# A recurrent layer with a gated MLP: recurrence and gate computed one block late, a low-rank product made earlier, normalising moved to ScalarE

## Chip, cores and metric

One Trainium2 chip, all 8 NeuronCores. The batch of 16 sequences is split, two to a core; each core works on its own 8192 rows of 1024 features and nothing is exchanged. The metric is device time in microseconds (us) of the slowest core. In this text PE is TensorE (matmul), DVE is VectorE, ACT is ScalarE, POOL is GpSimd, SP is SyncE, which issues the weight DMAs.

## What is computed

Cut to what matters (a LayerNorm, an RWKV recurrence, an MLP with quantised weights and low-rank additions, and a gate):

```python
xn = layernorm(x)                                   # over 1024 features
xk, xv, xr = [xn * m + shift(xn) * (1 - m) for m in (mix_k, mix_v, mix_r)]
k, v, r = xk @ Wk.T, xv @ Wv.T, xr @ Wr.T
# over time t, per channel, with running sums p, q and running maximum o:
y = (A * p + Bc * v) / (A * q + Bc)                 # A, Bc: exponentials against the maximum
s = (sigmoid(r) * y) @ Wo.T
h = gelu(xn @ Wq_fc.T + b_fc + 2 * (xn @ A_fc.T) @ B_fc.T)        # 4096 wide
h = h @ Wq_proj.T + b_proj + 2 * (h @ A_proj.T) @ B_proj.T        # 1024 wide
out = x + s * silu(h)
```

Wq is W rounded to 8 bits with one scale for the whole matrix. A_fc and A_proj have rank 16.

## The kernel before

Everything is written out by hand: each engine has one list of instructions in the order in which the code emits them, and waits on semaphores where an operand, a buffer or a PSUM bank is not ready. An engine never passes a waiting instruction. So the order of the calls in the main loop is the order of work on each engine.

A first part (some 370 us) loads the weights, quantises them and stores them as bf16 in scratch. Then the rows go through in 16 chunks of 512 time steps. Features lie on the 128 partitions, so a [1024 x 512] matrix is 8 tiles of 128x512. Loop step j (0 to 16) does the attention part of chunk j and the projection part of chunk j-1:

- **Blocks b = 0 to 7.** PE makes K, V, R of block b (8 matmuls each, helper mm8, line 389), then for chunk j-1 the output product So (8 matmuls on rw) and the projection Gp (32 matmuls on hh, plus one with the low-rank intermediate mid2, line 641). In block 0, PE also makes M2 (32 matmuls, line 626), from which ACT makes mid2 (line 629). That is 65 matmuls of 512 columns a block.
- **wkv_front (lines 494 to 506):** DVE runs a max-add scan over K (opq) and a subtraction (dd); ACT makes three exponentials of dd (ex). **wkv_gate (511):** ACT makes the exponential er of R.
- **wkv_scan (522 to 543):** nine DVE operations on ex, V, er: a clamp (522), two products with V (524, 525), two scans (531, 533), four more (535 to 541); then ACT takes the logarithm and exponential of dn (542, 543) as a reciprocal. **wkv_out (554):** DVE multiplies nm by dn into rw.
- **The gate of the block before:** gate_act: ACT makes the exponential sg of Gp (564), DVE clamps it (567). gate_rec: ACT takes logarithm and exponential (571, 573). gate_out: three DVE operations (580, 583 with So, 584) write xy, and store_y sends it off from the ACT queue.
- **LayerNorm of chunk j+1:** ln_stats in even blocks (DVE 419 to 421, then two tiny ACT operations 422, 424), ln_apply in odd blocks (DVE 433: subtract the mean, multiply by the inverse deviation, write xnn in bf16). load_x and load_xy issue DMAs from the ACT queue.
- **fc stage, fb = 0 to 31:** PE makes M1 (8 matmuls, line 683), ACT makes mid1 from it (686); then for each fb 8 matmuls of W_fc and one with mid1 (694) into a PSUM bank H, and ACT writes hh by Gelu (697). After fb 3, 8, 13 and 18 PE transposes a quarter of xnn (455), ACT copies it (459) and DVE makes xk, xv, xr of the next chunk (468, 473).

PSUM has 8 banks, handed out in turn by bank(): the n-th allocation can be written only when the (n-8)-th has been read. A block takes five (K, V, R, So, Gp). So V of block b+2 gets the bank of So of block b, and Gp of block b+1 gets the bank of V of block b. M2 and M1 take one bank each and shift this.

The order of one block is set by these lines (before):

```python
if held is not None:
    gate_act(held[0], held[1])
if att:
    wkv_front(j, b, K)
    wkv_gate(b, Rp)
if held is not None:
    gate_rec(held[0])
if att and b > 0:
    wkv_out(j, b - 1)
if held is not None:
    gate_out(*held)
    store_y(j - 1, held[0])
...
if att:
    wkv_scan(j, b, Vp)
```

## Time and profile before

| | |
|---|---|
| time, 3 runs | median 4134.03 us (4132.33 to 4136.86) |
| profiled execution | 4130.54 us; span of the slowest core (core 7) 4128.9 us |
| spans of the 8 cores | 4117.5 to 4128.9 us |
| busy: PE / DVE / ACT | 3259.5 us (79%) / 2130.5 us (52%) / 1348.6 us (33%) |
| mean granted TensorE clock | 0.93 |
| chunk steps j = 1 to 14 | 545.04 us to 3815.24 us of the span, 14 steps |

The span runs from the first to the last instruction of a core; 1.6 us of the profiled time lie around it. Busy shares are means over stages: in the first 370 us PE hardly works, later it is the busiest engine.

### The profile page before, as it was taken

The page shows a single profiled execution, that of the slowest core. Times are in us where ns is not written, and L with a number is a line of the kernel's source. Part 1 is how long each engine was busy: PE and PEld are TensorE (multiplying, and loading weights), DVE is VectorE, ACT ScalarE, POOL GpSimd, SP SyncE. Part 2 cuts the span into 40 slices and gives each one's busy share as a digit, 9 for nine tenths or more (in the row PEclk, how much of TensorE's full clock was granted, in tenths as well). Part 3 has the DMA queues.
Part 4 walks back from the last instruction along what each step waited for, and adds up shares of the span by engine and source line. Part 5 has one row for each costly group of instructions (what it writes and reads, how often), then busy time and mean ns, then how long its engine had stood idle before and what let it go on. Part 6 is the DMA issues. An engine that isn't in the chain of part 4 may idle for free.

```text
span 4128.9 us, 45737 instructions; the slowest of 8 cores (4117.5 to 4128.9 us)
## 1 busy us (share of the span) xinstructions
PE 3259.5 (79%) x14086; PEld 1315.1 (32%) x14086; DVE 2130.5 (52%) x2889; ACT 1348.6 (33%) x1942; POOL 110.8 (3%) x262
## 2 busy tenths in 40 slices
PE   0004697988889797988889797988889797988989
PEld 0001233433333332433333342333333243333333
DVE  1456646463645546463745546373654546364532
ACT  1232333333333333333333333333333333333332
POOL 0000000000000000000000000000000000000000
PEclk9999798999999898999989898998989898999999
DMA  9744253543535353443535343453535354453533
GB/s 302 252 164 145 69 155 119 147 144 118 158 105 168 105 161 116 143 150 112 161 103 165 108 158 120 135 160 108 158 106 163 112 155 125 131 160 102 155 108 118
DMA packets 294494, 582.66 MB, mean 141 GB/s; under 512 B 31697, under 2 KB 31954, under 8 KB 294242
## 3 DMA queue, kind: packets, MB, share of 16 engines
q1 hardware_dynamic: 234208, 453.74, 36.9%
q10 hardware_dynamic: 60050, 125.99, 8.9%
q8 instruction: 121, 1.98, 0.2%
q14 instruction: 115, 0.94, 0.1%
HBM read 520.89 MB, written 58.72 MB: 140 GB/s over the span
## 4 chain that ended last, share of the span: by engine, by line
PE 43%; DVE 31%; ACT 13%; issue 7%; SPq 3%; DMA 2%; DVEq 1%; ACTq 1%
PE ps L389 35%; PE ps L694 4%; DVE opq L533 3%; DVE opq L531 3%; DVE opq L494 3%; PE ps L626 3%; SPq L194 3%; DVE gg L580 2%; DVE xy L584 2%; ACT sg L564 2%; DVE gg L583 2%; ACT ex L504 2%; ACT sg L573 2%; ACT sg L571 2%; DVE dd L498 2%
## 5 line engine op out<-in xcount | busy, mean ns | idle before, releaser
L389 PE MATMUL ps<-xct,wt 128*128 128x512 bf16 x4096 | 1031.8, 396 | 72.1 <-DVE gg L583 72.1
L389 PE MATMUL ps<-hh,wt 128*128 128x512 bf16 x4096 | 904.9, 379 | 0.0
L697 ACT ACTIVATE hh<-ps,bfc,scl 128x512 bf16<-128x512 f32 x512 | 397.8, 777 | 671.0 <-PE ps L694 670.8
L389 PEld LDWEIGHTS ps<-xct,wt 128*128 128x128 bf16 x4096 | 370.7, 100 | 584.8 <-issue 240.9
L389 PEld LDWEIGHTS ps<-hh,wt 128*128 128x128 bf16 x4096 | 400.8, 98 | 483.2
L389 PE MATMUL ps<-xv,wt 128*128 128x512 bf16 x1024 | 292.0, 437 | 200.0 <-DVE gg L583 200.0
L542 ACT ACTIVATE dn<-dn 128x512 f32<-128x512 f32 x128 | 80.7, 630 | 1107.9 <-DVE dn L540 1107.9
L694 PE MATMUL ps<-mid,b_fc 16*128 16x512 bf16 x512 | 202.4, 395 | 208.0 <-ACT mid L686 208.0
L494 DVE TENSOR_TENSOR_SCAN opq<-ntd,opq,ps 128x512 f32<-128x512 f32 x128 | 163.5, 1277 | 323.8 <-PE ps L389 321.0
L468 DVE TENSOR_TENSOR xdf<-xct 128x512 f32<-128x512 bf16 x128 | 88.2, 689 | 432.7 <-ACT xct L459 432.7
L580 DVE SCALAR_TENSOR_TENSOR gg<-ps,bpjs,sg 128x512 f32<-128x512 f32 x128 | 96.1, 751 | 391.4 <-ACT sg L573 391.4
L389 PE MATMUL ps<-xr,wt 128*128 128x512 bf16 x1024 | 267.7, 409 | 15.1 <-DVE dd L498 15.1
L389 PE MATMUL ps<-xk,wt 128*128 128x512 bf16 x1024 | 248.6, 385 | 21.8 <-DVE xk L473 19.7
L389 PE MATMUL ps<-rw,wt 128*128 128x512 bf16 x1024 | 242.2, 379 | 0.0
L389 PEld LDWEIGHTS ps<-xv,wt 128*128 128x128 bf16 x1024 | 104.4, 107 | 366.6 <-issue 284.6
L336 PE MATMUL ps<-eyef,amx 128*1 128x128 f32 x2 | 0.7, 372 | 260.7 <-DVE amx L333 260.7
L567 DVE TENSOR_SCALAR sg<-sg 128x512 f32<-128x512 f32 x128 | 54.7, 427 | 279.7 <-ACT sg L564 279.7
L502 ACT ACTIVATE ex<-dd,etd 128x512 f32<-128x512 f32 x128 | 92.4, 722 | 299.3 <-DVE dd L498 299.2
L694 PEld LDWEIGHTS ps<-mid,b_fc 16*128 16x128 bf16 x512 | 46.8, 91 | 437.5 <-issue 437.5
L522 DVE TENSOR_SCALAR ex<-ex 128x1024 f32<-128x1024 f32 x128 | 88.0, 688 | 188.2 <-ACT ex L504 188.2
L533 DVE TENSOR_TENSOR_SCAN opq<-ex,opq,bv 128x512 f32<-128x512 f32 x128 | 164.4, 1284 | 13.7 <-DVE opq L531 0.5
L531 DVE TENSOR_TENSOR_SCAN opq<-ex,opq 128x512 f32<-128x512 f32 x128 | 163.9, 1280 | 0.0
(79 smaller groups left out, 3003.6 us busy)
## 6 DMA issues: line engine op xcount, KB each, us to landing
wt<-s_fc SPq DMA_DIRECT2D x512, 256.0 KB, 2.6
wt<-s_pj SPq DMA_DIRECT2D x512, 256.0 KB, 2.8
wt<-s_wk SPq DMA_DIRECT2D x128, 256.0 KB, 2.8
wt<-s_wv SPq DMA_DIRECT2D x128, 256.0 KB, 2.7
wt<-s_wr SPq DMA_DIRECT2D x128, 256.0 KB, 2.7
xnat<-xd ACTq DMA_DIRECT2D x64, 512.0 KB, 5.0
wt<-s_wo SPq DMA_DIRECT2D x128, 256.0 KB, 2.8
xy<-xt ACTq DMA_DIRECT2D x128, 256.0 KB, 2.9
```

Of the source, the lines that this page charges most:

```text
L194: return sch.emit(eng, lambda e: e.dma_start(out=out, in_=in_), ins, outs, chan, 16, True, chan)
L389: PE(lambda e, q=q: e.matmul(b.ap, w.ap[:, q * 128:(q + 1) * 128], rhs[q].ap, start=(start and q == 0), stop=(stop and q == 7)), [w, rhs[q ...
L468: V(lambda e: e.tensor_tensor(d.ap, cur.ap, prv.ap, ALU.subtract), [cur, prv], [d])
L494: V(lambda e: e.tensor_tensor_scan(o.ap, ntd(b, b + 1).ap.broadcast_to([128, T]), K.ap, c0[0].ap, ALU.add, ALU.max), [ntd(b, b + 1), K, c0 ...
L502: S(lambda e: e.activation(out=e2.ap, in_=d.ap, func=AF.Exp, bias=etd(b, b + 1).ap), [d, etd(b, b + 1)], [e2])
L522: V(lambda e: e.tensor_scalar(both.ap, both.ap, 1.0, None, ALU.min), [both], [both])
L531: V(lambda e: e.tensor_tensor_scan(q.ap, a2.ap, e2.ap, c0[2].ap, ALU.mult, ALU.add), [a2, e2, c0[2]], [q])
L533: V(lambda e: e.tensor_tensor_scan(p.ap, a2.ap, bvt.ap, c0[1].ap, ALU.mult, ALU.add), [a2, bvt, c0[1]], [p])
L580: V(lambda e: e.scalar_tensor_tensor(u.ap, G_.ap, bpjs(b, b + 1).ap, t.ap, ALU.add, ALU.mult), [G_, bpjs(b, b + 1), t], [u])
L626: PE(lambda e, fb=fb, a=a, M2=M2: e.matmul(M2.ap[0:R, :], a.ap, hb[fb].ap, start=(fb == 0), stop=(fb == FB - 1)), [a, hb[fb]], [M2], fb == ...
L694: PE(lambda e, bt=bt, H=H: e.matmul(H.ap, bt.ap, mid1().ap, start=False, stop=True), [bt, mid1()], [H], True)
L697: S(lambda e, fb=fb, H=H: e.activation(out=hb[fb].ap, in_=H.ap, func=AF.Gelu, scale=sfc.ap, bias=bfc(fb, fb + 1).ap), [H, sfc, bfc(fb, fb ...
```

## The change

Seven things, all in the order of calls, none in what is computed:

1. The loop over blocks runs to b = 8. In block b, wkv_scan and wkv_out now work on block b-1 (kp), behind wkv_front of block b. In block 8 only the leftovers of block 7 run.
2. gate_act and gate_rec of block b-1 (gp) both stand ahead of wkv_front of b; gate_out of b-1 stands behind wkv_scan of b-1.
3. wkv_out of b-1 stands behind gate_out of b-1.
4. M2 and mid2 come, on ACT, behind the exponentials of block 0.
5. M1 and mid1 are made in block 6, between R and So, instead of after block 7.
6. ln_apply is one DVE operation of 128x1 (the negative mean times the inverse deviation) and one ACT Identity of 128x1024 with scale and bias per partition, instead of one DVE operation of 128x1024.
7. A check at build time that a PSUM bank is read only by its present owner.

```diff
@@ ln_apply
-            V(lambda e: e.tensor_scalar(o.ap, x().ap, m.ap, r.ap, ALU.subtract,
-                                        ALU.mult), [x(), m, r], [o])
+            V(lambda e: e.scalar_tensor_tensor(m.ap, m.ap, -1.0, r.ap, ALU.mult,
+                                               ALU.mult), [m, r], [m])
+            S(lambda e: e.activation(out=o.ap, in_=x().ap, func=AF.Identity,
+                                     scale=r.ap, bias=m.ap), [x(), m, r], [o])
@@ main loop
-            for b in range(8):
-                if att:
+            kp = gp = None
+            for b in range(9):
+                if att and b < 8:
                     K, Vp, Rp = bank(), bank(), bank()
...
+                if gp is not None:
+                    gate_act(*gp[:2])
+                    gate_rec(gp[0])
+                if att and b < 8:
+                    wkv_front(j, b, K)
+                    wkv_gate(b, Rp)
+                if kp is not None:
+                    wkv_scan(j, *kp)
+                if ffn and b == 0:
+                    M2 = bank()
...
+                if att and b == 6:
...
+                    M1 = bank()
...
+                if ffn and b < 8:
                     So, Gp = bank(), bank()
...
-                if held is not None:
-                    gate_act(held[0], held[1])
-                if att:
-                    wkv_front(j, b, K)
-                    wkv_gate(b, Rp)
-                if held is not None:
-                    gate_rec(held[0])
-                if att and b > 0:
-                    wkv_out(j, b - 1)
-                if held is not None:
-                    gate_out(*held)
-                    store_y(j - 1, held[0])
+                if gp is not None:
+                    gate_out(*gp)
+                    store_y(j - 1, gp[0])
                 if ffn and b + 2 < 8:
                     load_xy(j - 1, b + 2)
-                if att:
-                    wkv_scan(j, b, Vp)
-                if att and j + 1 < NCH:
+                if kp is not None:
+                    wkv_out(j, kp[0])
+                if att and b < 8 and j + 1 < NCH:
                     if b % 2 == 0:
                         ln_stats(j + 1, b // 2)
                     else:
                         ln_apply(j + 1, b // 2)
...
+                kp = (b, Vp) if att else None
+                gp = (b, Gp, So) if ffn else None
...
-            wkv_out(j, 7)
...
-            M1 = bank()
```

Three places where the instructions stand differently. First DVE, from the clamp of the gate on, in block 2 of chunk 1, in the kernel before (an even number at the end of opq, dd, ex, bv, nm, dn, er is an even block, odd is odd):

```order
L567 TENSOR_SCALAR sg_97<-sg_97 128x512
L494 SCALAR_TENSOR_TENSOR opq_82<-ntd,opq_82,ps 128x512
L498 TENSOR_TENSOR dd_84<-ps,opq_82 128x512
L554 TENSOR_TENSOR rw_81<-nm_91,dn_93 128x512
L580 SCALAR_TENSOR_TENSOR gg_99<-ps,bpjs,sg_97 128x512
L583 TENSOR_TENSOR gg_99<-gg_99,ps 128x512
L584 SCALAR_TENSOR_TENSOR xy_101<-gg_99,scl,xy_101 128x512
L522 TENSOR_SCALAR ex_86<-ex_86 128x1024
L524 TENSOR_TENSOR bv_88<-ex_86,ps 128x512
L525 SCALAR_TENSOR_TENSOR nm_90<-ex_86,ps 128x512
L531 SCALAR_TENSOR_TENSOR opq_82<-ex_86,opq_82 128x512
L533 SCALAR_TENSOR_TENSOR opq_82<-ex_86,opq_82,bv_88 128x512
```

and in the changed kernel, from the same clamp of sg_97:

```order
L572 TENSOR_SCALAR sg_97<-sg_97 128x512
L499 SCALAR_TENSOR_TENSOR opq_82<-ntd,opq_82,ps 128x512
L503 TENSOR_TENSOR dd_84<-ps,opq_82 128x512
L527 TENSOR_SCALAR ex_87<-ex_87 128x1024
L529 TENSOR_TENSOR bv_89<-ex_87,ps 128x512
L530 SCALAR_TENSOR_TENSOR nm_91<-ex_87,ps 128x512
L536 SCALAR_TENSOR_TENSOR opq_83<-ex_87,opq_83 128x512
L538 SCALAR_TENSOR_TENSOR opq_83<-ex_87,opq_83,bv_89 128x512
L540 SCALAR_TENSOR_TENSOR dn_93<-ex_87,opq_83 128x512
L543 TENSOR_SCALAR er_95<-er_95 128x512
L545 TENSOR_TENSOR dn_93<-er_95,dn_93 128x512
L546 TENSOR_TENSOR nm_91<-nm_91,opq_83 128x512
```

Before, everything from the clamp of ex on is of the same block as the scan ahead of it (opq_82, ex_86); now it is of the block before (ex_87, opq_83), and the three operations on gg and xy, which stood between, come behind these nine.

Second ACT, from the reciprocal of dn in block 1 to the gate of block 1, before:

```order
L542 ACTIVATE dn_93<-dn_93 128x512
L543 ACTIVATE dn_93<-dn_93 128x512
L194 DMA xnat_69<-xd 128x1024
L564 ACTIVATE sg_97<-ps,nbpj,scl 128x512
L502 ACTIVATE ex_86<-dd_84,etd 128x512
L504 ACTIVATE ex_86<-dd_84,ntd 128x512
L506 ACTIVATE ex_86<-dd_84,uu 128x512
L511 ACTIVATE er_94<-ps 128x512
L571 ACTIVATE sg_97<-sg_97,one 128x512
L573 ACTIVATE sg_97<-sg_97 128x512
L194 DMA yt<-xy_101 128x512
```

and in the changed kernel:

```order
L547 ACTIVATE dn_92<-dn_92 128x512
L548 ACTIVATE dn_92<-dn_92 128x512
L197 DMA yt<-xy_100 128x512
L197 DMA xy_103<-xt 128x512
L438 ACTIVATE xnn<-xnat_69,aggr 128x1024
L197 DMA xnat_69<-xd 128x1024
L569 ACTIVATE sg_97<-ps,nbpj,scl 128x512
L576 ACTIVATE sg_97<-sg_97,one 128x512
L578 ACTIVATE sg_97<-sg_97 128x512
L507 ACTIVATE ex_86<-dd_84,etd 128x512
L509 ACTIVATE ex_86<-dd_84,ntd 128x512
```

The store and load of xy, and a new activation that writes xnn (128x1024), now stand between the reciprocal of dn and the exponential sg_97 of the next gate; the logarithm and exponential of sg stand right behind it, ahead of the exponentials ex.

Third PE, at the end of the blocks of chunk 1 before:

```order
L389 MATMUL ps<-hh,wt_114 128x512 x8
L389 MATMUL ps<-hh,wt_115 128x512 x8
L641 MATMUL ps<-mid_68,b_pj 128x512
L683 MATMUL ps<-xct_73,a_fc 16x512 x8
L389 MATMUL ps<-xct_73,wt_116 128x512 x8
L694 MATMUL ps<-mid_67,b_fc 128x512
L389 MATMUL ps<-xct_73,wt_117 128x512 x8
```

in the changed kernel in block 6:

```order
L392 MATMUL ps<-xk,wt_118 128x512 x8
L392 MATMUL ps<-xv,wt_119 128x512 x8
L392 MATMUL ps<-xr,wt_120 128x512 x8
L652 MATMUL ps<-xct_73,a_fc 16x512 x8
L392 MATMUL ps<-rw_80,wt_121 128x512 x8
L392 MATMUL ps<-hh,wt_104 128x512 x8
```

and at the end of its blocks:

```order
L392 MATMUL ps<-hh,wt_114 128x512 x8
L392 MATMUL ps<-hh,wt_115 128x512 x8
L666 MATMUL ps<-mid_68,b_pj 128x512
L392 MATMUL ps<-xct_73,wt_116 128x512 x8
L693 MATMUL ps<-mid_67,b_fc 128x512
L392 MATMUL ps<-xct_73,wt_117 128x512 x8
```

The 8 matmuls on a_fc now stand between R and So of block 6, and the first W_fc product follows the last projection directly.

Of the kernel before, what the change touches and what calls it, by code (L numbers as in the profile page):

```python
# [9 lines left out]
AF = mybir.ActivationFunctionType  # L10
# [6 lines left out]
R = 16  # L17
# [24 lines left out]
class Sch:  # L42
# [5 lines left out]
    def __init__(self):  # L48
        self.ops = {e: [] for e in self.ENGS}
        self.cnt = {"pe": 0, "v": 0, "s": 0, "g": 0}  # L50
        self.guar = {e: {} for e in self.ENGS}
        self.wrote = {}
        self.read = {}

    def emit(self, eng, fn, ins, outs, sem, step, inc=True, queue=None):
# [45 lines left out]
def build_nc():  # L101
# [36 lines left out]
    with ctx:  # L138
# [469 lines left out]
        for j in range(NCH + 1):  # L608
            att = j < NCH
            ffn = j > 0  # L610
            held = None
            if att and j + 1 < NCH:
                load_x(j + 1, 0)
                load_x(j + 1, 1)
            for b in range(8):
                if att:
                    K, Vp, Rp = bank(), bank(), bank()
                    mm8(K, wtile(s_w["k"], "k", b), cut(xk), True, True, True)
                    mm8(Vp, wtile(s_w["v"], "v", b), cut(xv), True, True, True)
                    mm8(Rp, wtile(s_w["r"], "r", b), cut(xr), True, True, True)  # L620
                if ffn:
                    if b == 0:
                        M2 = bank()
                        for fb in range(FB):
                            a = a_pj(fb * R, (fb + 1) * R)
                            PE(lambda e, fb=fb, a=a, M2=M2: e.matmul(  # L626
                                M2.ap[0:R, :], a.ap, hb[fb].ap, start=(fb == 0),
                                stop=(fb == FB - 1)), [a, hb[fb]], [M2], fb == FB - 1)
                        S(lambda e, M2=M2: e.activation(out=mid2().ap, in_=M2.ap[0:R, :],
                                                 func=AF.Copy, scale=tpj.ap[0:R, :]),  # L630
                          [M2, tpj], [mid2()])
                        load_xy(j - 1, 0)
                        load_xy(j - 1, 1)
                    So, Gp = bank(), bank()
                    mm8(So, wtile(s_w["o"], "o", b), cut(rw[(j - 1) % 2]),
                        True, True, True)
                    for g in range(4):
# [5 lines left out]
                       [bt, mid2()], [Gp], True)  # L643

                if held is not None:
                    gate_act(held[0], held[1])
                if att:
                    wkv_front(j, b, K)
                    wkv_gate(b, Rp)
                if held is not None:  # L650
                    gate_rec(held[0])
                if att and b > 0:  # L652
                    wkv_out(j, b - 1)
                if held is not None:
                    gate_out(*held)
                    store_y(j - 1, held[0])
                if ffn and b + 2 < 8:
                    load_xy(j - 1, b + 2)
                if att:
                    wkv_scan(j, b, Vp)  # L660
                if att and j + 1 < NCH:
                    if b % 2 == 0:
                        ln_stats(j + 1, b // 2)
                    else:
                        ln_apply(j + 1, b // 2)
                        if b < 4:  # L666
                            load_x(j + 1, b // 2 + 2)
                if ffn:
                    held = (b, Gp, So)
            if held is not None:  # L670
                gate_act(held[0], held[1])
                gate_rec(held[0])
                gate_out(*held)
                store_y(j - 1, held[0])
# [6 lines left out]
            for q in range(8):
                a = a_fc(q * R, (q + 1) * R)
                PE(lambda e, q=q, a=a, M1=M1, xq=xb[q]: e.matmul(  # L683
                    M1.ap[0:R, :], a.ap, xq.ap, start=(q == 0), stop=(q == 7)),
                   [a, xb[q]], [M1], q == 7)
            S(lambda e, M1=M1: e.activation(out=mid1().ap, in_=M1.ap[0:R, :], func=AF.Copy,  # L686
                                     scale=tfc.ap[0:R, :]), [M1, tfc], [mid1()])
            if j + 1 < NCH:
# [118 lines left out]
```

How the kernel before makes its waits and increments, by code:

```python
            def replay(handle, name):  # L709
                for waits, fn, sem, step in sch.ops[name]:
                    for k, v in waits:
                        handle.wait_ge(semmap[k], v)
                    inst = fn(handle)
                    if sem is not None:
                        inst.then_inc(semmap[sem], step)
# [17 lines left out]
            @block.sync  # L733
            def _(e):
                replay(e, "sync")
                for k, v in sch.cnt.items():
                    e.wait_ge(semmap[k], v)
```

## Rows read from the trace of the kernel before

**Rows 1.** Busy time by stretch: stretch, us, engines (x instructions), PE clock, DMA share, GB/s.
```profile
545.04:779.21 234.17, 203.05 (x881) 81.90 (x882) 125.27 (x176) 79.47 (x120) 7.68 (x17) 0.93 0.45 136
...
2647.83:2881.89 234.06, 203.39 (x881) 82.00 (x882) 125.26 (x176) 79.46 (x120) 7.68 (x17) 0.92 0.44 135
...
3815.24:4040.57 225.33, 199.09 (x848) 79.70 (x848) 94.53 (x128) 73.65 (x108) 1.13 (x6) 0.94 0.44 131
...
2819.60:2881.80 62.20, 62.20 (x285) 23.82 (x284) 21.80 (x32) 25.37 (x32) 0.00 (x0) 1.00 0.39 114
```

**Rows 2.** Sums of waits: engine, line, releaser: us in all, times, longest.
```profile
PE ps L389 <- DVE gg L583: 272.1, 89, 5.5
...
PE ps L694 <- ACT mid L686: 208.0, 16, 27.0
```

**Rows 3.** Timeline of PE, chunk step at 2647.8 us: start, us, line, tiles, count.
```profile
2647.76 1.90 PE L389 MATMUL ps<-xk,wt 128*128 128x512 bf16 x8
...
2669.11 1.90 PE L389 MATMUL ps<-xk,wt 128*128 128x512 bf16 x8
...
2683.34 1.90 PE L389 MATMUL ps<-xk,wt 128*128 128x512 bf16 x8
...
2817.40 1.91 PE L389 MATMUL ps<-xct,wt 128*128 128x512 bf16 x8
...
2819.56 0.62 PE L455 MATMUL ps<-eyeb,xnn 128*128 128x128 bf16 x8
```

**Rows 4.** Timeline of all engines, block 2 of that step; in brackets wait and releaser.
```profile
2692.54 0.43 DVE L567 TENSOR_SCALAR sg<-sg 128x512 f32<-128x512 f32 x1 [1.40 <-ACT sg L564]
...
2694.87 0.68 DVE L554 TENSOR_TENSOR rw<-nm,dn 128x512 bf16<-128x512 f32 x1
...
2698.92 0.75 DVE L580 SCALAR_TENSOR_TENSOR gg<-ps,bpjs,sg 128x512 f32<-128x512 f32 x1 [3.37 <-ACT sg L573]
...
2700.61 1.89 PE L389 MATMUL ps<-xv,wt 128*128 128x512 bf16 x8 [1.13 <-DVE gg L583]
...
2701.32 0.68 DVE L522 TENSOR_SCALAR ex<-ex 128x1024 f32<-128x1024 f32 x1
...
2701.47 0.35 ACTq L194 DMA_DIRECT2D yt<-xy  x1
...
2702.78 0.68 DVE L525 SCALAR_TENSOR_TENSOR nm<-ex,ps 128x512 f32<-128x512 f32 x1
...
2708.50 0.69 DVE L419 BATCH_NORM_STATS2 stat<-xnat 128x6 f32<-128x512 f32 x1
...
2708.80 0.63 ACT L543 ACTIVATE dn<-dn 128x512 f32<-128x512 f32 x1
...
2710.89 0.76 ACT L564 ACTIVATE sg<-ps,nbpj,scl 128x512 f32<-128x512 f32 x1
...
2711.76 0.43 DVE L567 TENSOR_SCALAR sg<-sg 128x512 f32<-128x512 f32 x1 [1.46 <-ACT sg L564]
```

**Rows 5.** Groups by line and shape: count | busy us, mean ns | idle before.
```profile
L697 ACT ACTIVATE hh<-ps,bfc,scl 128x512 bf16<-128x512 f32 x512 | 397.8, 777 | 671.0 <-PE ps L694 670.8
...
L511 ACT ACTIVATE er<-ps 128x512 f32<-128x512 f32 x128 | 73.4, 573 | 1.2 <-PE ps L389 1.2
...
L459 ACT COPY xct<-ps 128x1024 bf16<-128x1024 bf16 x64 | 64.2, 1003 | 19.7 <-DVE xr L473 17.6 <-PE ps L455 1.9 <-ACT hh L697 0.2
...
L433 DVE TENSOR_SCALAR xnn<-xnat,aggr 128x1024 bf16<-128x1024 f32 x64 | 51.7, 809 | 3.2 <-ACT aggr L424 3.2
...
L697 ACT ACT_TABLE_LOAD x16 | 20.5, 1283 | 13.2 <-PE ps L694 13.2
```

**Rows 6.** Timeline of PE at the end of that step's blocks.
```profile
2794.08 3.57 PE L389 MATMUL ps<-xct,wt 128*128 128x512 bf16 x8 [4.82 <-DVE gg L583]
...
2809.84 0.58 PE L694 MATMUL ps<-mid,b_fc 16*128 16x512 bf16 x1 [12.19 <-ACT mid L686]
```

**Rows 7.** Timeline of PE, the same place in chunk step 0.
```profile
474.04 0.58 PE L694 MATMUL ps<-mid,b_fc 16*128 16x512 bf16 x1 [27.00 <-ACT mid L686]
```

More of the change, by code:

```diff
@@ L53, in __init__ @@
         self.read = {}
+        self.owner = {}
     def emit(self, eng, fn, ins, outs, sem, step, inc=True, queue=None):
@@ L71, in emit @@
                 if c[0] == "P":
+                    assert self.owner[c] is t
                     for k, v in self.read.get(c, {}).items():
@@ L94, in emit @@
             for c in t.cells:
+                self.owner[c] = t
                 self.wrote[c] = tok
@@ L610, in build_nc @@
             ffn = j > 0
-            held = None
             if att and j + 1 < NCH:
@@ L620, in build_nc @@
                     mm8(Rp, wtile(s_w["r"], "r", b), cut(xr), True, True, True)
[L621 to L633, printed above, removed]
+                if gp is not None:
+                    gate_act(*gp[:2])
+                    gate_rec(gp[0])
@@ new lines, in build_nc @@
+                if att and b < 8:
[5 more added lines that the diff above has]
+                    M2 = bank()
+                    for fb in range(FB):
+                        a = a_pj(fb * R, (fb + 1) * R)
+                        PE(lambda e, fb=fb, a=a, M2=M2: e.matmul(
+                            M2.ap[0:R, :], a.ap, hb[fb].ap, start=(fb == 0),
+                            stop=(fb == FB - 1)), [a, hb[fb]], [M2], fb == FB - 1)
+                    S(lambda e, M2=M2: e.activation(
+                        out=mid2().ap, in_=M2.ap[0:R, :], func=AF.Copy,
+                        scale=tpj.ap[0:R, :]), [M2, tpj], [mid2()])
+                    load_xy(j - 1, 0)
+                    load_xy(j - 1, 1)
@@ new lines, in build_nc @@
+                if att and b == 6:
+                    k = j % 2
+                    xb = [xc(k, q) for q in range(8)]
+                    M1 = bank()
+                    for q in range(8):
+                        a = a_fc(q * R, (q + 1) * R)
+                        PE(lambda e, q=q, a=a, M1=M1, xq=xb[q]: e.matmul(
+                            M1.ap[0:R, :], a.ap, xq.ap, start=(q == 0),
+                            stop=(q == 7)), [a, xb[q]], [M1], q == 7)
+                    S(lambda e, M1=M1: e.activation(
+                        out=mid1().ap, in_=M1.ap[0:R, :], func=AF.Copy,
+                        scale=tfc.ap[0:R, :]), [M1, tfc], [mid1()])
@@ L667, in build_nc @@
                             load_x(j + 1, b // 2 + 2)
[L668 to L674, printed above, removed]
+                kp = (b, Vp) if att else None
+                gp = (b, Gp, So) if ffn else None
             if not att:
                 break
-            wkv_out(j, 7)
-            k = j % 2
-            xb = [xc(k, q) for q in range(8)]
-            M1 = bank()
[L681 to L687, printed above, removed]
             if j + 1 < NCH:
```

## Prediction

> **What bounds the kernel now.** I first read the stretches [rows 1]. Steps 1 to 14 are alike (234.17 us the first, 234.06 one in the middle; (3815.24-545.04)/14 = 233.6 on average), with PE busy for 203 us at a mean granted clock of 0.92 to 0.93. What would PE need without waits? In the timeline of PE [rows 3] block 0, which has M2 too, takes 2669.11-2647.76 = 21.35 us and the next block 14.23, or 0.219 a matmul, so M1's eight take 1.75. A group of the fc stage takes 2819.56-2817.40 = 2.16. The rest of that stage, 28 groups and four transposes, takes 2881.89-2819.56 = 62.3 us, so the transposes add 62.3-28x2.16 = 1.8. Together 21.35+7x14.23+1.75+32x2.16+1.8 = 193.6 us. Some 40 us of a step are thus waits, and matmuls at the lower clock behind them. The fc stretch shows PE busy throughout at clock 1.00, its 2.4 GHz level [rows 1].
>
> The sums of waits name two [rows 2]: 272.1 us for line 583 (the last read of So, whose bank V wants two blocks on) and 208.0 us for mid1, once a step. The timeline of block 2 shows why 583 is late [rows 4]: DVE needs 2711.76-2692.54 = 19.2 us from one gate clamp (567) to the next, where PE needs 14.23. In it DVE waits 3.37 us for sg, whose logarithm stands on ACT behind the exponentials of the same block, and 1.46 at the clamp. So a loop from DVE over ACT back to DVE sets the pace, and PE follows. At the end of the blocks PE waits 4.82 us for a bank, then 12.19 for mid1 [rows 6], which ACT makes only when block 7 is done. Transfers don't count: blocks 1 and 2 ran at PE's rate, and no wait here names a DMA.
>
> **The change part by part.** Let t be the start of the clamp 567 in a block.
>
> Even blocks. Clamp, max-add scan and subtraction take 2694.87-2692.54 = 2.33 us. The nine operations of wkv_scan, now on exponentials one block old, take 2708.50-2701.32 = 7.18 without a wait. gate_out takes 2701.32-2698.92 = 2.40, without its 3.37: sg's logarithm and exponential now come straight behind the clamp, and ACT operations of that size take 0.6 to 0.8 [rows 5], so sg is ready near t+2 and wanted at t+9.5. wkv_out takes 0.68; the reciprocal it needs ended 2708.80+0.63-2701.32 = 8.1 us behind the start of the nine, now t+10.4, and is wanted at t+11.9: hidden, and dear only if it slips by 1.5 us. At t+12.59 DVE begins ln_stats; from there to the gate's exponential are 2710.89-2708.50 = 2.39 and to the clamp 0.87 [rows 4]. Clamp to clamp: 15.85 instead of 19.2.
>
> Odd blocks. The store of xy was issued 2701.47-2698.92 = 2.55 behind the start of 580, now t+12.06. Store and load take 0.35 each [rows 4] and some gap, say 0.45, so ACT reaches the Identity at t+12.95; the 128x1 multiplication on DVE lies beside the issues. The Identity is in no row. Bounds: 0.81, the DVE operation it replaces, and 1.55, two Gelus of half its size (777 ns). I take 1.2: an ACT copy of its size is 1.00, and the Gelu, with scale and bias operands, is 0.20 above the exponential 511, which has none [rows 5]. Behind it comes the gate's exponential at t+14.15 and the clamp at t+15.0; in blocks 1 and 3 the issue of load_x, which needs the Identity done, makes it t+15.5.
>
> So the normalising is now on the loop. Left on DVE (0.81) it would end at t+13.4, with ACT free at t+12.95 or, with load_x, 13.4; the clamp would follow at t+13.8 to 14.3, some 1.2 us sooner. Over blocks 1, 3 and 5 of 14 steps that is 50 us: this part alone costs in my sum, and without it the time would be near 3585.
>
> The Trainium skill (ScalarE: Activation LUTs, Rules for kernel authors) says to put additions and multiplications on VectorE, not ScalarE, which speaks against this part. The same page (What ACT_TABLE_LOAD costs) gives 186 ns plus 0.833 ns an element plus 93 ns for each pointer operand, an estimate of 1.22 us; the sum would be the same by it.
>
> A whole step. K of block 1 starts at 21.35 and takes 1.75, so t of block 1 is about 23. Blocks 1 to 6 add 15.5+15.5+15.0+3x15.85 = 93.6: t of block 7 is 116.6. There So wants V's bank of block 6, read by 525 at t+2.33+(2702.78-2701.32)+0.68+0.2 = t+4.7; So and Gp then take 41/65 of 14.23 = 9.0, and the fc stage starts at 130.3. In the blocks between, PE needs 14.23 of about 15.6 and waits 1.2 to 1.6 for V's bank; the old wait for So's is gone (PE started V 1.69 behind the start of 580 [rows 4], now t+11.2, and wants it later). The fc stage takes 32x2.16+1.8 = 71 without the 12.19 for mid1, made in block 6. Its cover is thin at one place: ACT reaches the first Gelu only behind the store of block 7's xy in block 8. Without a scan of its own ahead, that store comes near t+10.1; its issue (0.45), a table load of 1.28 and the Gelu's 0.78 [rows 5] make t+12.6, which is 15.0+12.6 = 27.6 behind block 7's t. PE wants that bank for its eighth group, 13.7+7x2.16+0.45 = 29.3 behind the same t. Beyond this margin of 1.7 us each further one is PE's. The step takes 201.3; 32.3 saved, 452 in 14 steps.
>
> Step 15 has no LayerNorm, so DVE needs 12.6 a block and PE decides: 193.6-1.8 plus two waits of 1.2 for V's bank in blocks 1 and 7 (M2 and M1 shift the banks), 194.2 against 225.33 [rows 1]: 31 saved. In step 0, which has no gate, DVE alone decides and its work hardly shrinks, so the first Gelu stays about where it was; but of the 27.00 us that PE waited there for mid1 [rows 7], it can now fill seven groups, 7x2.16 = 15 saved (between 0 and 27). Moving M2 behind the exponentials of block 0 saves nothing: PE waited for none of it. Step 16 and the first part stay.
>
> Sum: 452+31+15 = 498, span 4128.9-498 = 3631. With 1.6 us around the span, and 3.5 by which the median lies above the profiled execution: 3636, which I forecast as **3635 us**.
>
> **Rivals.** *PE decides everywhere*: ACT is quicker than I think, and steps take 193.6+2.4 = 196.0: 5.3 less in 14 steps, 3560. For it: DVE alone has only 12.6 to 14.4 us of work a block. Against: the exponential of the gate stands behind LayerNorm's ACT part in ACT's order.
>
> *The new short gaps cost clock*: behind the wait of 4.82 eight matmuls took 3.57 us instead of 1.89 [rows 6]. If every gap of 1.2 to 1.6 did so, PE would need 14.23+1.7+0.3 = 16.2 a block, 0.8 more than DVE's loop: 7x15x0.8 = 84, 3720. Against: behind the wait of 1.13 they took 1.89 [rows 4]. Any further wait of 0.8 us a block gives the same.
>
> *The Identity needs another activation table*: two loads of 1.283 in blocks 1, 3, 5, 2.57x3x14 = 108, 3743. Against: the loads counted are 16, one a step before Gelu [rows 5], and copies on ACT come between exponentials with none of their own. The Trainium skill (ScalarE: Activation LUTs, Table sets) has identity in every set; no run here shows it yet.
>
> *The delay by a block doesn't uncouple*: if DVE still met its waits, only mid1's 208.0 [rows 2] would go: 3926. Against: the nine operations now read the other buffer.
>
> *Slower*: a denser PE is granted a lower clock. It decides below 196.0/233.6 = 0.84 on average; at 0.8 a step would take 245 and the whole some 4290. Against: 62 us of unbroken work at 1.00 [rows 1]. The Trainium skill (TensorE: Matmul & The Clock Gate, Part 1) has a peak-current limit of 13/16 with three or more cores of a die in dense matmuls, by which steps would take 241 us, estimated, and the time be 4230; the fc stretch at 1.00 disagrees with it.
>
> **How the numbers follow.** Chances: forecast 0.62 (own range 3595 to 3680: the Identity's bounds give -16 and +15, step 0 gives 15 up and 12 down, the thin cover the rest), PE decides 0.08, short gaps or another wait 0.13, table 0.06, no uncoupling 0.04, slower 0.03, unforeseen 0.04. The range 3570 to 3745 takes in the forecast and most of the gap and table cases, some 8 in 10. A measurement of this kernel can tell about 0.2% from no change; faster by more than that in all cases but the slower one and a little of the unforeseen: 0.96, same 0.01, slower 0.03.
>
> **What would show it.** Right: DVE's clamp every 15 to 16 us, even blocks a little longer, with 0.9 to 2.4 us of wait ahead of it and none at 580; PE's waits mostly at the projection behind line 530 (525 before), about 1.5 each; none at the fc stage's start; steps near 201. Wrong: a table load in odd blocks; matmuls above 1.89 a group of eight within the blocks; PE waiting at the eighth fc group; 580 still waiting for sg.

## Result: 3642 us, 0.881 of the time before

The changed kernel takes 3641.97 us (median; 3641.55 to 3642.21) against 4133.73 us beside it: ratio 0.8809, interval 0.8792 to 0.8826. One more run, in which the cores of one die were granted a lower TensorE clock, took 3946.96 us; such runs are left out here and below (of v_reads_first five of seven, of the equally dense v_first_ln_vector one of five, of the kernel before six of 22). The forecast was 3635 us with a range of its own of 3595 to 3680.

The profiled execution took 3641.74 us, its span (core 2) 3640.2 us, the eight cores lie between 3631.6 and 3640.2 us, and the mean granted clock is 0.990 to 0.995 on all of them. Line numbers are those of the changed kernel: the gate's exponential and clamp, 564 and 567 before, are now 569 and 572; the second product with V, 525, is 530; the three operations of gate_out, 580, 583 and 584, are 585, 588 and 589; the exponentials stand from 507 on; the Identity is 438. mid1 is made at 655, its fc product is 693, and the Gelu is 696.

The page of the changed kernel, busy time and the granted clock in 40 slices of the span:

```profile
PE 3116.9 (86%) x13814; PEld 1288.0 (35%) x14086; DVE 2078.4 (57%) x2889; ACT 1428.2 (39%) x2006; POOL 103.9 (3%) x262
...
PEclk9999899999999999999999999999999999999999
```

PE's share rose from 79 to 86%, though it does the same matmuls. The stretches show why. In the columns of [rows 1], here are a stretch of a step's length that begins within step 1, a whole step (from its first K matmul to that of the next), and step 15:

```profile
550.00:751.60 201.60, 194.08 (x867) 80.33 (x883) 121.95 (x176) 84.47 (x124) 7.39 (x17) 1.00 0.54 157
2550.69:2752.23 201.54, 193.58 (x864) 80.12 (x880) 121.94 (x176) 84.46 (x124) 6.87 (x17) 1.00 0.54 157
3357.64:3551.88 194.24, 191.11 (x833) 78.53 (x848) 94.30 (x128) 74.45 (x108) 1.13 (x6) 1.00 0.53 152
```

A step fell from 234.06 to 201.54 us. Its waits fell from 30.7 us (234.06-203.39) to 8.0 (201.54-193.58), that is 22.7. The other 9.8 come from PE's busy time, which fell from 203.39 to 193.58: the granted clock is 1.00 in the whole step (the 2.4 GHz level) where it was 0.92 on average. PE's own work is now close to the 193.6 that the prediction had worked out as its need.

The sums of waits of the changed kernel (engine, line, releaser: us in all, times, longest):

```profile
DVE sg L572 <- ACT sg L569: 551.6, 128, 75.9
...
PE ps L339 <- DVE amx L336: 264.4, 2, 150.7
...
PE ps L392 <- DVE nm L530: 120.5, 91, 7.4
```

The two rows that named the bound before [rows 2] are gone. No wait of PE for line 588 is left, and mid1 is waited for 0.3 us in all, as the groups below show at line 693. In their place PE waits 91 times, 1.32 us on average, for line 530, the last read of V's bank. The 264.4 us belong to the first part, where the weights are quantised; before, that wait was 260.7. The largest wait of DVE is for the gate's exponential at 569: 29.7 us a step in steps 1 to 14 where it was 10.5 at 567 before. Some 14 to 15 us of it come in block 1, ahead of the first clamp of a step; the rest is the loop at work.

That loop in the timeline (all engines, us from the span's start, length, what, in brackets the wait and its releaser), blocks 1 to 3 of the step at 2550.69:

```profile
2573.08 0.43 DVE L572 TENSOR_SCALAR sg<-sg 128x512 f32<-128x512 f32 x1 [14.18 <-ACT sg L569]
...
2574.11 1.28 DVE L499 TENSOR_TENSOR_SCAN opq<-ntd,opq,ps 128x512 f32<-128x512 f32 x1 [0.60 <-PE ps L392]
...
2578.32 1.89 PE L392 MATMUL ps<-rw,wt 128*128 128x512 bf16 x8 [0.93 <-DVE nm L530]
...
2583.22 0.74 DVE L585 SCALAR_TENSOR_TENSOR gg<-ps,bpjs,sg 128x512 f32<-128x512 f32 x1
...
2585.76 0.35 ACTq L197 DMA_DIRECT2D yt<-xy  x1
2586.20 0.40 ACTq L197 DMA_DIRECT2D xy<-xt  x1
...
2586.76 1.24 ACT L438 ACTIVATE xnn<-xnat,aggr 128x1024 bf16<-128x1024 f32 x1 [2.61 <-DVE aggr L436]
...
2588.07 0.33 ACTq L197 DMA_DIRECT2D xnat<-xd  x1
...
2588.51 0.78 ACT L569 ACTIVATE sg<-ps,nbpj,scl 128x512 f32<-128x512 f32 x1 [0.51 <-ACT xnn L438]
...
2589.39 0.43 DVE L572 TENSOR_SCALAR sg<-sg 128x512 f32<-128x512 f32 x1 [3.04 <-ACT sg L569]
...
2596.83 0.69 DVE L540 SCALAR_TENSOR_TENSOR dn<-ex,opq 128x512 f32<-128x512 f32 x1 [0.46 <-DVE opq L538]
...
2604.55 0.76 ACT L569 ACTIVATE sg<-ps,nbpj,scl 128x512 f32<-128x512 f32 x1
...
2605.42 0.43 DVE L572 TENSOR_SCALAR sg<-sg 128x512 f32<-128x512 f32 x1 [1.46 <-ACT sg L569]
```

Read it from clamp to clamp. In odd block 1 the chain on ACT is store 2585.76, load 2586.20, Identity 2586.76, load_x 2588.07, gate's exponential 2588.51, and only then the clamp, 2589.39-2573.08 = 16.31 us behind the one before, of which DVE spent 3.04 waiting for this chain. In even block 2 the clamp comes 2605.42-2589.39 = 16.03 later. Line 585 has no wait any more, where [rows 4] had 3.37 at 580. The eight matmuls that follow PE's wait of 0.93 take 1.89, as after no wait.

The end of the blocks, same step; t7 is the clamp at 2667.74:

```profile
2667.74 0.43 DVE L572 TENSOR_SCALAR sg<-sg 128x512 f32<-128x512 f32 x1 [1.45 <-ACT sg L569]
...
2681.33 1.91 PE L392 MATMUL ps<-xct,wt 128*128 128x512 bf16 x8
...
2692.91 1.28 ACT L696 ACT_TABLE_LOAD   x1 [2.05 <-PE ps L693]
2694.21 2.78 ACT L696 ACTIVATE hh<-ps,bfc,scl 128x512 bf16<-128x512 f32 x4
...
2696.89 1.91 PE L392 MATMUL ps<-xct,wt 128*128 128x512 bf16 x8
```

The fc stage starts at t7+13.59 without a wait, against 4.82 and 12.19 us of waits in [rows 6]. The first Gelu ends at 2694.21+0.78 = 2694.99, and PE's eighth group starts at 2696.89 on time: the thin cover held, with 1.9 us to spare.

The groups by line and shape (count | busy us, mean ns | idle before):

```profile
L438 ACT ACTIVATE xnn<-xnat,aggr 128x1024 bf16<-128x1024 f32 x64 | 79.4, 1241 | 153.4 <-DVE aggr L436 138.5 <-issue 11.8 <-DVE opq L492 3.2
...
L696 ACT ACT_TABLE_LOAD x16 | 20.5, 1283 | 30.7 <-PE ps L693 28.7 <-DVE xy L589 2.0
...
L585 DVE SCALAR_TENSOR_TENSOR gg<-ps,bpjs,sg 128x512 f32<-128x512 f32 x128 | 95.3, 744 | 13.1 <-ACT sg L578 13.1
```

```profile
L693 PE MATMUL ps<-mid,b_fc 16*128 16x512 bf16 x512 | 197.3, 385 | 0.4 <-ACT mid L655 0.3
```

The Identity takes 1.241 us and needs no table of its own: no load stands at line 438, and there are 16 at the Gelu, as in [rows 5], and 17 elsewhere, as before.

### The profile page after: what moved, and what is told of

It is laid out like the page before. It is cut to its first block, busy times and chain, and to the rows that moved or that the text cites. A ratio compares the mean times of both kernels' runs of the same rounds, so it can differ in the third digit from the quotient of the medians.

```text
span 3640.2 us, 45774 instructions; the slowest of 8 cores (3631.6 to 3640.2 us)
## 1 busy us (share of the span) xinstructions
PE 3116.9 (86%) x13814; PEld 1288.0 (35%) x14086; DVE 2078.4 (57%) x2889; ACT 1428.2 (39%) x2006; POOL 103.9 (3%) x262
## 4 chain that ended last, share of the span: by engine, by line
PE 49%; DVE 32%; issue 6%; ACT 5%; SPq 3%; DMA 3%; ACTq 1%; DVEq 1%
PE ps L392 40%; PE ps L693 4%; DVE opq L499 4%; DVE opq L538 3%; SPq L197 3%; PE ps L638 3%; DVE opq L536 3%; DVE dd L503 2%; DVE bv L529 2%; DVE ex L527 2%; ACT sg L569 2%; DVE nm L530 2%; DVE dn L540 2%; DVE gg L588 2%; DVE nm L546 2%
## 5 line engine op out<-in xcount | busy, mean ns | idle before, releaser
L392 PE MATMUL ps<-xct,wt 128*128 128x512 bf16 x4000 | 968.2, 381 | 9.6 <-DVE nm L530 3.7
L696 ACT ACTIVATE hh<-ps,bfc,scl 128x512 bf16<-128x512 f32 x512 | 387.7, 781 | 475.2 <-PE ps L693 475.0
L392 PEld LDWEIGHTS ps<-xct,wt 128*128 128x128 bf16 x4096 | 360.6, 98 | 478.0 <-issue 111.4
L392 PE MATMUL ps<-xr,wt 128*128 128x512 bf16 x1023 | 244.4, 382 | 4.4 <-DVE nm L530 4.3
L392 PE MATMUL ps<-xv,wt 128*128 128x512 bf16 x976 | 241.8, 382 | 2.6 <-issue 0.2
L339 PE MATMUL ps<-eyef,amx 128*1 128x128 f32 x2 | 0.7, 372 | 264.4 <-DVE amx L336 264.4
L538 DVE TENSOR_TENSOR_SCAN opq<-ex,opq,bv 128x512 f32<-128x512 f32 x128 | 164.3, 1283 | 13.7 <-DVE opq L536 0.5
L569 ACT ACTIVATE sg<-ps,nbpj,scl 128x512 f32<-128x512 f32 x128 | 98.3, 768 | 181.5 <-PE ps L666 167.1
L392 PEld LDWEIGHTS ps<-rw,wt 128*128 128x128 bf16 x1024 | 95.1, 97 | 177.8 <-issue 72.9
L553 POOL COPY car<-opq 128x3 f32<-128x3 f32 x112 | 76.8, 685 | 2537.9 <-DVE opq L538 2537.9
L392 PEld LDWEIGHTS ps<-xk,wt 128*128 128x128 bf16 x1024 | 90.8, 98 | 158.8 <-issue 69.6
L392 PEld LDWEIGHTS ps<-xr,wt 128*128 128x128 bf16 x1024 | 100.7, 98 | 127.2 <-issue 8.1
```

The lines of the kernel that those rows point to most:

```text
L392: PE(lambda e, q=q: e.matmul(b.ap, w.ap[:, q * 128:(q + 1) * 128], rhs[q].ap, start=(start and q == 0), stop=(stop and q == 7)), [w, rhs[q ...
L538: V(lambda e: e.tensor_tensor_scan(p.ap, a2.ap, bvt.ap, c0[1].ap, ALU.mult, ALU.add), [a2, bvt, c0[1]], [p])
L553: G(lambda e: e.tensor_copy(cb3, w3[:, :, 512:513]), [opq(i, r, 512, 513) for r in range(3)], [car(b * 3, b * 3 + 3)])
L569: S(lambda e: e.activation(out=t.ap, in_=G_.ap, func=AF.Exp, scale=npj.ap, bias=nbpj(b, b + 1).ap), [G_, npj, nbpj(b, b + 1)], [t])
L696: S(lambda e, fb=fb, H=H: e.activation(out=hb[fb].ap, in_=H.ap, func=AF.Gelu, scale=sfc.ap, bias=bfc(fb, fb + 1).ap), [H, sfc, bfc(fb, fb ...
```

## The experiments

Two groups. The first takes the change apart (ln_on_vector, m1_late, m1_early_only, identity_twice). The second asks what the remaining 8 us of waits a step hang on (ln_scalar_late, gate_rec_behind, v_reads_first, v_first_ln_vector). The theory is that of the prediction: in the blocks a loop DVE, ACT, DVE sets the pace, because ACT works in order and the gate's exponential stands behind LayerNorm's part. Its main rival is that PE or its clock sets it. "Step" is the mean of chunk steps 1 to 14, from the first matmul of one M2 to the next: 233.59 before, 201.63 after.

### ln_on_vector: the changed kernel with the normalising back on DVE

```diff
-            V(lambda e: e.scalar_tensor_tensor(m.ap, m.ap, -1.0, r.ap, ALU.mult,
-                                               ALU.mult), [m, r], [m])
-            S(lambda e: e.activation(out=o.ap, in_=x().ap, func=AF.Identity,
-                                     scale=r.ap, bias=m.ap), [x(), m, r], [o])
+            V(lambda e: e.tensor_scalar(o.ap, x().ap, m.ap, r.ap, ALU.subtract,
+                                        ALU.mult), [x(), m, r], [o])
```

> The changed kernel with one part undone: the normalising is one VectorE operation again. My theory (the loop from the gate's clamp over VectorE and ScalarE back to the clamp sets the pace, and the Identity lies on it): odd blocks get 0.8 to 1.2 us shorter, three of them count per step, 14 steps: 35 to 50 us less, 3592 to 3607 us. Rival, that taking 0.81 us from VectorE is a gain: 3642 plus 3 x 0.8 x 14, near 3675. Rival, that neither is on the path: 3642.

Measured 3607.6 us (ratio 0.8737, 0.8722 to 0.8752), step 199.17. So this part of the change costs 34 us, as the prediction had said of its direction; it had said 50 (3.6 a step), and 2.46 were found. That is just beyond the edge of what this theory had expected (3607). The clamps of this kernel (570; 497 is the max-add scan, 392 PE's K) in blocks 1 to 4 of one step:

```profile
2548.18 0.43 DVE L570 TENSOR_SCALAR sg<-sg 128x512 f32<-128x512 f32 x1 [15.99 <-ACT sg L567]
...
2563.55 0.43 DVE L570 TENSOR_SCALAR sg<-sg 128x512 f32<-128x512 f32 x1 [1.44 <-ACT sg L567]
2564.54 1.28 DVE L497 TENSOR_TENSOR_SCAN opq<-ntd,opq,ps 128x512 f32<-128x512 f32 x1 [0.56 <-PE ps L392]
...
2580.24 0.43 DVE L570 TENSOR_SCALAR sg<-sg 128x512 f32<-128x512 f32 x1 [1.46 <-ACT sg L567]
...
2594.89 0.43 DVE L570 TENSOR_SCALAR sg<-sg 128x512 f32<-128x512 f32 x1 [1.40 <-ACT sg L567]
```

Block 1 takes 15.37 instead of 16.31, block 3 14.65 instead of 15.62 (by the same clamps in the two traces), and block 5, which has no load_x, 13.82 instead of 14.99: 3.08 gained in the three. But DVE is now early enough to wait 0.56 us for K in block 2 and gives that much back, which leaves 2.52.

### m1_late: the changed kernel with M1 and mid1 back behind block 7

```diff
-                if att and b == 6:
-                    k = j % 2
-                    xb = [xc(k, q) for q in range(8)]
-                    M1 = bank()
...
             if not att:
                 break
+            k = j % 2
+            xb = [xc(k, q) for q in range(8)]
+            M1 = bank()
...
```

> The changed kernel with M1 and mid1 back behind the blocks, so only the uncoupling by a block and the normalising are left. My theory: mid1 then stands on ScalarE behind what is left of block 7, PE waits some 9 us for it and runs the next groups at the lower clock, some 13 us a step, 15 in step 0: 3642 + 210 = 3850 us. Rival, that mid1's wait was only the old long chain of block 7 and mostly goes away with the uncoupling: at most 3700.

Measured 3840.75 us (0.9297, 0.9275 to 0.9320), step 214.47, mean granted clock 0.966 to 0.969. The wait for mid1 is back in the sums of waits of this kernel:

```profile
PE ps L692 <- ACT mid L683: 179.3, 16, 24.8
...
PE ps L392 <- DVE nm L530: 117.3, 90, 7.4
```

and in the timeline of one step:

```profile
2835.27 0.58 PE L692 MATMUL ps<-mid,b_fc 16*128 16x512 bf16 x1 [10.41 <-ACT mid L683]
```

It is 10.4 us a step, near the 12.19 of [rows 6], and 24.8 in step 0; the waits in the blocks are those of the changed kernel. So the early M1 is worth 199 us on top of the rest (3840.75-3641.97).

### m1_early_only: the kernel before with M1 and mid1 in block 6

```diff
                     mm8(Rp, wtile(s_w["r"], "r", b), cut(xr), True, True, True)
+                if att and b == 6:
+                    k = j % 2
+                    xb = [xc(k, q) for q in range(8)]
+                    M1 = bank()
...
             wkv_out(j, 7)
-            k = j % 2
-            xb = [xc(k, q) for q in range(8)]
-            M1 = bank()
...
```

> The kernel before with one part alone: M1 and mid1 in block 6. My theory: blocks keep their pace of 18 to 19 us; PE can go on with W_fc groups until it wants the bank of the first one, some 14 us saved a step, 15 in step 0: 4134 - 222 = 3912 us. If the two parts add up, this saving and that of the kernel without early M1 make about 500. Rival, that the early M1 was most of the gain: near 3700. Rival, that it only moves the wait to the banks: 4100 or more.

Measured 3942.9 us (0.9547, 0.9528 to 0.9566), step 221.83. It saves 188 us, some 30 less than expected: 11.8 a step, not 13.8. The sums of waits of this kernel (580 and 583 are gate_out, as before):

```profile
DVE gg L580 <- ACT sg L573: 392.7, 128, 3.6
...
PE ps L389 <- DVE gg L583: 290.7, 104, 5.4
...
PE ps L455 <- DVE xnn L433: 103.6, 19, 68.0
```

mid1's wait is gone, the loop's wait (580, then PE behind 583) is as large as before, 3.07 us a block. New are shorter ones: in the step whose fc stage starts at 2897.49, PE waits 2.78 us for a bank there, 0.46 for xnn at the transposes and 2.02 for a bank behind them, and the eight matmuls behind the first and the last of these took 2.76 and 2.48 us instead of 1.91. PE reaches that stage before the leftovers of block 7 are done on DVE. Block 5 is also longer, 18.23 us from clamp to clamp instead of 17.66; mid1 now stands on ACT just ahead of the exponential that ends it. Together with m1_late this splits the gain: uncoupling with the normalising alone 290 us (4130.65-3840.75), early M1 alone 188, sum 478, both together 492. The two parts hardly touch each other. The places of wkv_out and of M2 (parts 3 and 4 of the change) were not tried by themselves.

### identity_twice: the Identity issued twice

The second one writes the same values again.

```diff
             S(lambda e: e.activation(out=o.ap, in_=x().ap, func=AF.Identity,
                                      scale=r.ap, bias=m.ap), [x(), m, r], [o])
+            S(lambda e: e.activation(out=o.ap, in_=x().ap, func=AF.Identity,
+                                     scale=r.ap, bias=m.ap), [x(), m, r], [o])
```

> The changed kernel with every Identity of the normalising issued twice (the same values written again). My theory: it lies between the store of xy and the next gate's exponential, on the loop, so each odd block that counts gets some 1.15 us longer: 3 x 1.15 x 14 = 48, 3690 us. Rival, that ScalarE has room (39 per cent busy) and hides it: 3642.

Measured 3705.21 us (0.8971, 0.8953 to 0.8988), step 206.42, 4.8 more. In the timeline of this kernel, block 1 of one step (574 is the clamp, 438 and 440 the two):

```profile
2621.53 0.43 DVE L574 TENSOR_SCALAR sg<-sg 128x512 f32<-128x512 f32 x1 [15.00 <-ACT sg L571]
...
2635.21 1.24 ACT L438 ACTIVATE xnn<-xnat,aggr 128x1024 bf16<-128x1024 f32 x1 [2.62 <-DVE aggr L436]
...
2636.54 1.24 ACT L440 ACTIVATE xnn<-xnat,aggr 128x1024 bf16<-128x1024 f32 x1
...
2639.18 0.43 DVE L574 TENSOR_SCALAR sg<-sg 128x512 f32<-128x512 f32 x1 [4.37 <-ACT sg L571]
```

Clamp to clamp is 17.65 where it was 16.31: 1.34 more, which is the distance from the one to the other (2636.54-2635.21 = 1.33). DVE's wait grows by the same, 3.04 to 4.37. The whole is 15 us more than the 3690 expected: averaged over steps 1 to 14, blocks 1 to 6 take 4.3 us more where 3 x 1.15 was expected, and the rest of the step, which the expectation left out, 0.5. ACT is busy 39% of the span, and yet each microsecond that is put ahead of the gate's exponential in an odd block lengthens the block by as much. An engine's share says nothing of that; its place in the loop does.

### ln_scalar_late: LayerNorm's ACT operations behind the exponentials of a later block

The two tiny operations of ln_stats and the Identity with its load_x go behind wkv_gate of the next block.

```diff
                     wkv_gate(b, Rp)
+                if att and j + 1 < NCH and b % 2 == 1:
+                    ln_root(b // 2)
+                if att and j + 1 < NCH and b % 2 == 0 and b > 0:
+                    ln_scale(j + 1, b // 2 - 1)
+                    if b < 5:
+                        load_x(j + 1, b // 2 + 1)
...
                         ln_apply(j + 1, b // 2)
-                        if b < 4:
-                            load_x(j + 1, b // 2 + 2)
```

> The changed kernel with the LayerNorm operations of ScalarE moved in its order: the two tiny ones behind the exponentials of the next block, the Identity behind those of the block after. Nothing else waits longer for them. My theory: the gate's exponential no longer stands behind them, VectorE's own work (12.7 and 14.4 us a block) is all that is left of the loop, and PE decides with 14.23 and two short waits: steps of 196 instead of 201.6, 3642 - 78 = 3564 us. Rival, that the pace is set by PE's waits for V's bank or by VectorE's work as such: 3642.

Measured 3560.08 us (0.8621, 0.8604 to 0.8637), step 196.11: PE waits twice a step for V's bank, 1.94 us together, and its own work takes 194.18. The first rival of the prediction had 193.6+2.4 = 196.0. In the sums of waits of this kernel (579 is the gate's exponential, 684 the end of Gp on PE, 582 the clamp):

```profile
DVE sg L582 <- ACT sg L579: 441.1, 100, 75.9
ACT sg L579 <- PE ps L684: 385.4, 92, 8.4
```

ACT now waits for PE's Gp 92 times (29 times and 167.1 us in the changed kernel): most often the gate's exponential is held up by PE now, not by what stands ahead of it on ACT. The 82 us between this and the changed kernel are thus what it costs to have LayerNorm's ACT operations and load_x ahead of the gate's exponential in ACT's order.

### gate_rec_behind: the gate's reciprocal behind the exponentials again

```diff
                 if gp is not None:
                     gate_act(*gp[:2])
-                    gate_rec(gp[0])
                 if att and b < 8:
                     wkv_front(j, b, K)
                     wkv_gate(b, Rp)
+                if gp is not None:
+                    gate_rec(gp[0])
```

> The changed kernel with one order undone: the logarithm and exponential of the gate stand behind the exponentials of the block again. My theory: sg is then ready near 6.5 us behind the clamp instead of 2, but wanted only at 9.5, since wkv_scan now stands between: 3642 us. Rival, that the place of these two is what ended the waits at gate_out: 1 us or more a block, 3700 and up.

Measured 3633.88 us (0.8802, 0.8789 to 0.8814), step 201.40. The steps don't notice it, as expected; the ratios' intervals overlap those of the changed kernel, and most of the 8 us lie ahead of the steps, where nothing was edited (the first M2 starts at 533.5 instead of 540.1 us). So once the nine operations stand between the clamp and gate_out, DVE has time enough for sg in either order, and that part of the change is worth nothing by itself.

### v_reads_first: the three operations that end V's use ahead of the gate

The clamp of ex and the two products with V (527, 529, 530) become a function of their own, called ahead of gate_act. They need only the block before.

```diff
+                if kp is not None:
+                    wkv_v(*kp)
                 if gp is not None:
                     gate_act(*gp[:2])
                     gate_rec(gp[0])
```

> The changed kernel with the first three operations of wkv_scan (clamp of ex, two products with V) ahead of the gate's clamp. They need nothing of the gate, so they fill the 1.5 to 3.0 us that VectorE waits there, and free V's bank some 3 us earlier. My theory: VectorE's loop falls to 14.4 in even and below 14.2 in odd blocks, PE's waits for V's bank go, and steps come near the floor of 193.6: 3642 - 14 x 7.5 - 2 = 3535 us, at most 3560. Rival, that ScalarE's order alone holds the clamp: 3642, as the clamp would come when it does now.

Measured 3522.78 and 3524.74 us (0.8535, 0.8519 to 0.8551). Step 193.85, step 15 186.8. The stretch of the 14 steps in this kernel, in the columns of [rows 1]:

```profile
532.25:3246.15 2713.90, 2713.90 (x12322) 1126.51 (x12321) 1711.16 (x2472) 1189.12 (x1737) 96.98 (x230) 1.00 0.54 163
```

PE is busy for all of it at clock 1.00, 2713.90/14 = 193.85 a step against the 193.6 worked out in the prediction. PE no longer waits for V's bank in the steps. The edit does two things at once: V's reads no longer stand behind the clamp, and three operations leave the way from the clamp to the store of xy, so the loop over ACT gets shorter too (the gate's exponential now waits for PE's Gp 85 times instead of 29). No run separates the two; ln_scalar_late, which takes only LayerNorm's part out of the loop, kept 1.94 us of waits for V's bank a step.

### v_first_ln_vector: the same, with the normalising on DVE

The two tiny ACT operations of ln_stats also go behind the exponentials of the next block.

```diff
+                if kp is not None:
+                    wkv_v(*kp)
...
-            S(lambda e: e.activation(out=o.ap, in_=x().ap, func=AF.Identity,
-                                     scale=r.ap, bias=m.ap), [x(), m, r], [o])
+            V(lambda e: e.tensor_scalar(o.ap, x().ap, m.ap, r.ap, ALU.subtract,
+                                        ALU.mult), [x(), m, r], [o])
...
+                if att and j + 1 < NCH and b % 2 == 1:
+                    ln_root(b // 2)
```

> The kernel with V's reads first, and with the normalising back on VectorE and the two tiny LayerNorm operations of ScalarE behind the exponentials of the next block. My theory: at PE's floor already, nothing more to gain: within 10 us of the kernel with V's reads first, 3530 to 3545. If VectorE's work of 0.81 more in odd blocks counted after all: 20 us or more above it.

Measured 3527.48 us (0.8543, 0.8531 to 0.8555), step 193.85, the same as v_reads_first to the hundredth. Where the normalising cost 34 us in the changed kernel, it costs nothing that can be seen here: PE is the bound, and both places lie beside it. These two are the fastest versions found, 0.968 of the changed kernel (3523.76/3641.97).

## Why the prediction was right

**What bounds.** It held that a loop from DVE over ACT to DVE paces the blocks and that mid1 stands at their end. m1_late and m1_early_only take one of the two away each and leave the other's wait standing, 179.3 and 290.7 us. identity_twice and ln_scalar_late show that the loop passes through ACT: what is put ahead of the gate's exponential lengthens a block by as much, and what is taken away gives time back.

**A step.** 201.63 against 201.3. By its parts, in the step shown: clamp of block 1 at 22.39 (23 forecast); blocks 1 to 6 together 2667.74-2573.08 = 94.66 (93.6); fc start 13.59 behind t7 (13.7); fc stage 2752.23-2681.33 = 70.90 (71). The 1.06 too much in the blocks lie mostly in block 1, 16.31 against 15.5. Of it 0.60 is DVE's wait for K at 2574.11, and that is the 0.6 by which the clamp came sooner: the sum had started the block where K is done. The rest lies in two even blocks of 16.03 where another took 15.68 (15.85 forecast); in each of these two DVE stood still for 0.46 us once, in block 2 at 2596.83. Two signs came out otherwise: the longest block is block 1, not an even one, and the wait ahead of the clamp reached 3.04 us, not 2.4.

**The Identity.** It took 1.241 us against 1.2. The estimate of 1.22 from the Trainium skill's figures (ScalarE: Activation LUTs, What ACT_TABLE_LOAD costs) agrees. So does the Trainium skill's rule to keep additions and multiplications off ScalarE (ScalarE: Activation LUTs, Rules for kernel authors): ln_on_vector was 34 us faster. v_first_ln_vector and v_reads_first show where that ends: in their order, with PE busy without a gap, the engine chosen makes no difference.

**The mis-sized term** is the worth of keeping the normalising on DVE, 50 forecast and 34 measured. It took 1.2 for each of three blocks. The trace of ln_on_vector has 0.94, 0.97 and 1.17, and 0.56 of them lost again where DVE waits for K: the sum let DVE's loop alone decide, and once it is that short PE has a say in it.

**The sum.** Steps 1 to 14 gave 447.4 (14x233.59-14x201.63; 452 forecast), step 15 gave 225.33-194.24 = 31.1 (31), step 0 gave 14.7 (15). 4.5 were lost ahead of step 0, on another core: the last mixed input let PE go on at 377.7 instead of 373.2 us. The first LayerNorm statistics, which the change leaves alone, already began at 332.2 instead of 327.9, so 4.3 of it lie ahead of all that the change touches. 447.4+31.1+14.7-4.5 = 488.7 = 4128.9-3640.2. The median lies 1.8 above the span, not the 5.1 that I had added from the runs before; that gave back 3.3 of what the other terms had missed. The sum had no term for the first of these two, and the second was 3.3 too large; that they nearly cancel is luck.

**The rivals.** *PE decides everywhere* (3560) is not what this kernel does, but what it comes to once LayerNorm's part is off the loop: ln_scalar_late took 3560.08. *Short gaps cost clock* fell for this kernel: behind waits of 0.9 to 1.6 us eight matmuls took 1.89, and the granted clock of the 14 steps is 1.00. In identity_twice, where one wait a step was 2.3 to 4.0 us, the eight matmuls behind it took between 1.89 and 3.55, and the granted clock was 0.99. *Another table* fell: no load at the Identity. *No uncoupling* fell: 585 waits 13.1 us in all, against 3.07 us a block in m1_early_only. *Slower by the clock* fell in the runs compared: 14 steps at clock 1.00 on a PE that is busy 96% of the time here and without a gap in v_reads_first. The Trainium skill's limit of 13/16 (TensorE: Matmul & The Clock Gate, Part 1) does not show in these rows, where all eight cores do such work.

## What to carry to other kernels

Follow the loop, not the busy shares: here ACT was busy 33 to 39% of the time, and still each microsecond ahead of one of its operations lengthened a block by as much, because the engine works in order and a loop passed through it. When PE waits for a bank, look for the last read of that bank and ask what stands ahead of it without need; moving three DVE operations ahead of a waiting one was worth 118 us, more than any choice of engine. When work is moved off an engine, ask first whether its new place is on the loop: the same Identity cost 34 us in one order and nothing in the other.

## What the hardware showed that was not expected

A copy of 128x3 on POOL takes 0.19 us or 0.64 to 0.72. The groups of POOL in the changed kernel (553 saves the carry of the scans, 495 brings it back, the same shape):

```profile
L553 POOL COPY car<-opq 128x3 f32<-128x3 f32 x112 | 76.8, 685 | 2537.9 <-DVE opq L538 2537.9
L495 POOL COPY opq<-car 128x3 f32<-128x3 f32 x112 | 21.0, 187 | 489.7 <-DVE nm L546 489.7
```

Two of the saves in the timeline:

```profile
2580.89 0.72 POOL L553 COPY car<-opq 128x3 f32<-128x3 f32 x1 [92.08 <-DVE opq L538]
...
2596.51 0.19 POOL L553 COPY car<-opq 128x3 f32<-128x3 f32 x1 [12.89 <-DVE opq L538]
```

In block 1 the save starts at 2580.89, 0.02 us behind a DVE operation with two inputs in SBUF (540, 2580.87 to 2581.56), and ends 0.05 behind its end. In block 2 the save came first (2596.51, 0.19 long), and it is 540 that starts late, 0.13 us behind the save's end: one of the halts of 0.46. Over the whole trace 110 of the 112 saves start behind the 540 of their block, take 0.64 to 0.72 and end 0.04 to 0.05 behind it. The two that start ahead of it take 0.19, and before just these two 540s DVE stood still for 0.46 us, before the other 126 for 0.10 to 0.11. The copy back (495) ran in 0.19 at 2583.43, beside 585 (2583.22 to 2583.96), which reads PSUM. The Trainium skill (SBUF — State Buffer, SBUF: two separate sides) states that DVE and GpSimd share a pair of ports under an exclusive lock, that whichever starts first holds it for its whole instruction, and that a DVE operation with two SBUF inputs takes part in it. These rows agree. No run tried it, and the other halt of 0.46 in this step (at 538, 2657.77) has no POOL operation beside it, so its cause stays open.
